# Splitting three weight pieces before the first pass and twelve on GpSimd, ten of them inside it

### What is the reference?

```python
# layer 0: 8 heads of 48, d_ff 1536
q, k, v = split_heads(x @ wq + bq), split_heads(x @ wk + bk), split_heads(x @ wv + bv)
scores = einsum('bhqd,bhkd->bhqk', q, k) * 48 ** -0.5 + adj[:, None]
attn_out = merge(softmax(scores) @ v) @ wo + bo
y = rmsnorm(x + attn_out, alpha1, gamma1)
y = rmsnorm(y + silu(y @ w1 + b1) @ w2 + b2, alpha2, gamma2)
x = layernorm(x + y)
# layer 1: 12 heads of 32
q, k, v = split_heads(x @ Wq + bq), split_heads(x @ Wk + bk), split_heads(x @ Wv + bv)
scores = q @ k^T / sqrt(32) + beta * adj, and -9e15 where adj <= 0
x = layernorm(x + merge(softmax(scores) @ v))
```

### What does the change do?

Only the query, key and value pieces of layer 0 are split before the loop by ScalarE and VectorE; their weights for the first pass are copied from `arena` straight into `wqk` and `wv`, and the split parts are also written to DRAM. The other twelve pieces are split by GpSimd, one after the other, with one raw buffer `R0` and one slot behind the queries and keys in `arena`: two (`wo` and the first quarter of `w1`) before its first pass, ten in it, between the sums on `X` and the first norm. GpSimd's first pass is therefore written out ahead of its loop. SyncE waits for the first of these before it loads `wo`, and for all of them before it loads the feed-forward weights. The DMAs of the constants `rowsc` are issued behind the biases and the first raw piece.

```diff
+        EARLY = 3
+        LATER = [6, *range(7, len(PIECES)), 3, 4, 5]
+        IN_START = 2
...
         @block.sync
         def _(sp):
+            for i in range(EARLY):
+                sp.dma_start(raw[i].rearrange("p (k n) -> p k n", k=KT), PIECES[i][0]).then_inc(raw_in[i], 16)
             for t in range(QT):
                 sp.dma_start(X[:, t, :], x[0, t * P:(t + 1) * P, :]).then_inc(x_in[t], 16)
...
+            for i in range(EARLY):
+
+                sp.wait_ge(w_lo, i + 1)
+                if i < 2:
+                    for u in (i, i + 2):
+                        sp.dma_start(f32(wqk[:, u, :]), f32(split_at(i)[:, u // 2 * 2 * KT * P:(u // 2 + 1) * 2 * KT * P])
+                                     ).then_inc(wqk_in[u], 16)
+                else:
+                    sp.dma_start(f32(wv[:]).rearrange("p h k n -> p (h k n)"), f32(split_at(i))).then_inc(wv_in, 16)
+            for i in range(EARLY):
+                parts = split_at(i).rearrange("p (d n) -> p d n", d=piece_outs(i))
+                for d, dst in enumerate(PIECES[i][2]):
+                    sp.dma_start(dst, f32(parts[:, d, :])).then_inc(split_out, 16)
+            sp.wait_ge(split_out, EARLY_OUT)
...
+                        wait_alone(sp, later_out, later_out_through(0))
                         sp.wait_ge(sum_ready, b * NSTEP + STEPS[0])
                         sp.dma_start(f32(wos[:]).rearrange("p h k n -> p (h k n)"), d_o).then_inc(wo_in, 16)
+                        wait_alone(sp, later_out, later_out_through(len(LATER) - 1))
                         sp.wait_ge(scores_ready, b * NSTEP + STEPS[0])
...
+            def split_later(k):
+
+                i = LATER[k]
+                wait_alone(pool, later_in, 16 * (k + 1))
+                if PIECES[i][1] is not None:
+                    step(nc.gpsimd.tensor_scalar(R0[:], R0[:], PIECES[i][1], None, ALU.mult))
+                if k > 0:
+                    wait_alone(pool, later_out, later_out_through(k - 1))
+                (hi, src), = split_parts(i, 0)
+                (lo, _), = split_parts(i, 1)
+                step(nc.gpsimd.tensor_copy(hi, src))
+                step(nc.gpsimd.tensor_tensor(lo, src, f32(hi), ALU.subtract))
+                if k + 1 < len(LATER):
+                    fetch(k + 1)
+                parts = split_at(i).rearrange("p (d n) -> p d n", d=piece_outs(i))
+                for d, dst in enumerate(PIECES[i][2]):
+                    pool.dma_start(dst, f32(parts[:, d, :])).then_inc(later_out, 16)
...
+            pool.wait_ge(split_out, EARLY_OUT)
+
+            def one_pass(b, first):
                 for u, c, parts in COPIES[0]:
                     copy_stacks(pool, b, 0, u, c, parts, 1)

                 for t in range(QT):
                     nc.gpsimd.tensor_tensor(X[:, t, :], X[:, t, :], bo_b, ALU.add).then_inc(xbo_ready, 1)
+                if first:
+
+                    for k in range(IN_START, len(LATER)):
+                        split_later(k)
                 for t in range(QT):
                     pool.wait_ge(sq_ready, b * 2 * QT + t + 1)
                     inverse_root(pool, b, t + 1, stat[:, t, 0:1], epsr, stat[:, t, 2:3]).then_inc(rms_ready, 1)
...
+            one_pass(0, True)
+            with nc.Fori(1, B, engines=[pool.engine], hint_back_edge=True) as b:
+                one_pass(b, False)
...
         @block.vector
         def _(dve):
-            dve.wait_ge(consts_in, 16 * 8)
-
-            for i in range(NP_):
+            for i in range(EARLY):
                 dve.wait_ge(w_hi, i + 1)
...
             for n in range(KT):
                 lo_unit(dve, 0, 0, n)
+
+            dve.wait_ge(split_out, EARLY_OUT)
+            for u in range(4):
+                dve.wait_ge(wqk_in[u], 16)
+            dve.wait_ge(wv_in, 16)
+            dve.wait_ge(bvb_in, 16 * 2)
```

More of the change, by code:

```diff
@@ L195, in gnn_kernel @@
         first = ExitStack()
-        sb("below_T0", [P, 20 * N], at=first)
+        sb("below_R0", [P, 16 * N], at=first)
+        R0 = sb("R0", [P, KT * D], at=first)
+        sb("below_T0", [P, 4 * N - KT * D], at=first)
         T0 = sb("T0", [P, TS, N], at=first)
@@ L243, in gnn_kernel @@
         w_lo = sem("w_lo")
-        split_out = [sem(f"split_out{i}") for i in range(3)]
+        split_out = sem("split_out")
+        bvb_in = sem("bvb_in")
+        later_in = sem("later_in")
+        later_step = sem("later_step")
+        later_out = sem("later_out")
         x_in = [sem(f"x_in{t}") for t in range(QT)]
@@ L314, in gnn_kernel, with split_at, raw_at @@
             PIECES.append((rows(w2)[:, i * KT:(i + 1) * KT, :], None, [d_ff[f][:, half:2 * half] for f in fs], "tiles"))
-        NP_ = len(PIECES)
         PW = 2 * KT * D
+        EARLY = 3
+        LATER = [6, *range(7, len(PIECES)), 3, 4, 5]
+        IN_START = 2
+        def split_at(i):
+            at = i * PW if i < EARLY else 16 * N + KT * D
+            return arena[:, at:at + PW]
+        def raw_at(i):
+            return raw[i] if i < EARLY else R0[:]
         def split_view(i, part):
-            s = arena[:, (i % 3) * PW:(i % 3 + 1) * PW]
+            s = split_at(i)
             kind = PIECES[i][3]
@@ L328, in raw_view @@
         def raw_view(i):
-            v = raw[i % 3]
+            v = raw_at(i)
             if PIECES[i][3] == "cols":
@@ L338, in split_parts @@
                 return [(dst, src)]
-            heads = raw[i % 3].rearrange("p (k n) -> p k n", k=KT)
+            heads = raw_at(i).rearrange("p (k n) -> p k n", k=KT)
             out_ = []
@@ L346, in split_parts, with later_out_through @@
             return out_
-        def all_split(q):
-            return 16 * sum(piece_outs(j) for j in range(q, NP_, 3))
         def piece_outs(i):
             return len(PIECES[i][2])
-        def outs_before(i):
-            return sum(piece_outs(j) for j in range(i % 3, i + 1, 3))
+        EARLY_OUT = 16 * sum(piece_outs(i) for i in range(EARLY))
+        def later_out_through(k):
+            return 16 * sum(piece_outs(i) for i in LATER[0:k + 1])
         def stack(is_k, h):
@@ L576, in feed_forward @@
             dve = nc.vector
+            dve.wait_ge(consts_in, 16 * 6)
             for k in range(KT, NC * KT):
@@ L730, in _ @@
             nc.gpsimd.memset(epsl, LN_EPS).then_inc(pconst_ready, 1)
[L732 to L735, removed]
             for w, r in enumerate((bq0, bk0)):
@@ L748, in _, with step, fetch @@
             pool.dma_start(betac, beta.partition_broadcast(P)).then_inc(bias_in, 16)
-            pool.wait_ge(consts_in, 16 * 8)
+            for i, r in enumerate((bv0, bv1)):
+                pool.dma_start(bvb[:, i, :], r.partition_broadcast(P)).then_inc(bvb_in, 16)
+            steps = [0]
+            def step(ins):
+                steps[0] += 1
+                ins.then_inc(later_step, 1)
+                wait_alone(pool, later_step, steps[0])
+            def fetch(k):
+                pool.dma_start(R0[:].rearrange("p (k n) -> p k n", k=KT), PIECES[LATER[k]][0]).then_inc(later_in, 16)
+            def split_later(k):
[14 more added lines that the diff above has]
+                    pool.dma_start(dst, f32(parts[:, d, :])).then_inc(later_out, 16)
+            fetch(0)
+            for i, r in enumerate((bo, b2, al1, ga1, al2, ga2)):
+                pool.dma_start(rowsc[:, i, :], r.partition_broadcast(P)).then_inc(consts_in, 16)
+            for k in range(IN_START):
+                split_later(k)
+            pool.wait_ge(consts_in, 16 * 6)
             pool.wait_ge(bias_in, 16 * BIASES)
@@ L752, in _ @@
             pool.wait_ge(pconst_ready, 4)
-            for q in range(3):
-                pool.wait_ge(split_out[q], all_split(q))
-            with nc.Fori(0, B, engines=[pool.engine], hint_back_edge=True) as b:
+            pool.wait_ge(split_out, EARLY_OUT)
+            def one_pass(b, first):
                 for u, c, parts in COPIES[0]:
@@ L812, in _ @@
                                      stat[:, t - 2, 12:13]).then_inc(ln_ready, 1)
+            one_pass(0, True)
+            with nc.Fori(1, B, engines=[pool.engine], hint_back_edge=True) as b:
+                one_pass(b, False)
         @block.scalar
         def _(act):
+            scaled = 0
+            for i in range(EARLY):
+                act.wait_ge(raw_in[i], 16)
+                if PIECES[i][1] is not None:
+                    nc.scalar.mul(raw[i], raw[i], PIECES[i][1]).then_inc(w_scaled, 1)
+                    scaled += 1
+                    act.wait_ge(w_scaled, scaled)
+                for dst, src in split_parts(i, 0):
+                    mm = nc.scalar.copy(dst, src)
+                mm.then_inc(w_hi, 1)
             act.wait_ge(bias_in, 16 * BIASES)
@@ L819, in _ @@
                 nc.scalar.mul(bqk[:, l, 0, :], bqk[:, l, 0, :], float(HD[l]) ** -0.5).then_inc(w_scaled, 1)
-            scaled = 2
-            for i in range(NP_):
[L822 to L831, removed]
+            act.wait_ge(w_scaled, scaled + 2)
             def hi_unit(b, l, n):
```

(13 more changed lines are left out.)

### What does the profiler show before the change?

The page is one execution under the profiler, slowest core; times in us unless marked ns, Lnnn a source line. Parts: engine busy times, 40 slices in busy tenths (PEclk is TensorE's granted clock), DMA queues, the critical chain, the costliest instruction groups (busy, mean ns, idle before and its releaser), DMA issues.

```text
span 4716.3 us, 122959 instructions
## 1 busy us (share of the span) xinstructions
PE 4506.8 (96%) x44044; PEld 3892.4 (83%) x44044; DVE 3090.7 (66%) x5896; ACT 3099.0 (66%) x5901; POOL 1132.6 (24%) x1206
## 2 busy tenths in 40 slices
PE   1999999999999999999999999999999999999998
PEld 1888888888888788887888878888788887888877
DVE  2564876549765597646966469664795548956488
ACT  2663876649675496755967459574695737956388
POOL 1012420224302342023410234102341024310343
PEclk9999999999999999999999999999999999999999
DMA  7131221321203312023120231202312113122131
GB/s 276 48 124 36 62 69 37 119 64 42 74 24 119 70 38 76 24 115 74 40 70 24 115 75 43 71 20 114 81 45 67 54 76 88 48 57 102 38 80 59
DMA packets 112138, 337.09 MB, mean 71 GB/s; under 512 B 20416, under 2 KB 43584, under 8 KB 107968
## 3 DMA queue, kind: packets, MB, share of 16 engines
q1 hardware_dynamic: 101424, 305.66, 20.0%
q0 software_dynamic: 10128, 23.62, 2.4%
HBM read 236.01 MB, written 30.28 MB: 56 GB/s over the span
## 4 chain that ended last, share of the span: by engine, by line
issue 47%; PE 37%; POOL 8%; DMA 3%; DVE 2%; ACT 2%; SPq 1%; POOLq 0%; DVEq 0%; ACTq 0%
PE ps L1179 15%; PE ps L1214 8%; PE ps L1125 7%; POOL stat L528 2%; PE ps L1066 2%; PE ps L1068 2%; PE ps L1067 2%; DMA arena<-stg 1%; POOL O L773 1%; POOL X L762 1%; POOL X L769 1%; POOL stat L526 1%; SPq L412 1%; ACT arena L422 1%; DMA O<-in_L_gnn_w 1%
## 5 line engine op out<-in xcount | busy, mean ns | idle before, releaser
L1017 DVE CUSTOM_DVE_ANT_0 T<-ps,A 128x1024 f32<-128x1024 f32 x1184 | 1431.7, 1221 | 498.6 <-PE ps L1158 478.7
L905 ACT ACTIVATE T<-T,nmax 128x1024 f32<-128x1024 f32 x1264 | 1462.6, 1161 | 18.9 <-DVE nmax L1017 18.8
L1179 PE MATMUL ps<-ident,T 128*128 128x128 f32 x10112 | 1327.2, 276 | 3.3 <-ACT PT L894 3.2
L1179 PEld LDWEIGHTS ps<-ident,T 128*128 128x128 f32 x10112 | 1141.8, 141 | 210.7 <-issue 128.2
L894 ACT COPY PT<-ps 128x512 f32<-128x512 f32 x1280 | 745.0, 583 | 473.3 <-PE ps L1179 471.9
L1214 PE MATMUL ps<-PT,V 128*48 128x128 f32 (+1 forms) x20480 | 875.6, 274 | 0.0
L1214 PEld LDWEIGHTS ps<-PT,V 128*48 128x48 f32 (+1 forms) x20480 | 760.0, 115 | 109.2 <-issue 103.9
L526 POOL TENSOR_TENSOR stat<-stat,small 128x1 f32<-128x1 f32 x256 | 67.6, 264 | 2622.3 <-ACT V L913 2012.8
L1031 DVE COPY PT<-ps 128x512 f32<-128x512 f32 x832 | 571.8, 687 | 114.0 <-PE ps L1179 113.6
L1125 PE MATMUL ps<-arena 96*128 96x512 f32 x1536 | 555.7, 443 | 20.8 <-DVE nmax L1017 18.8
L1158 PE MATMUL ps<-arena 48*128 48x512 f32 x3072 | 424.5, 408 | 0.0
(11 more groups left out here) (112 smaller groups left out, 6401.2 us busy)
## 6 DMA issues: line engine op xcount, KB each, us to landing
arena<-split_ff SPq DMA_DIRECT2D x96, 768.0 KB, 15.1
A<-in_adj SPq DMA_DIRECT2D x120, 512.0 KB, 3.5
wqk<-split_qk SPq DMA_DIRECT2D x100, 384.0 KB, 5.0
wv<-split_v SPq DMA_DIRECT2D x17, 1152.0 KB, 7.3
arena<-stg SPq DMA_DIRECT2D x120, 128.0 KB, 5.9
X<-in_x SPq DMA_DIRECT2D x72, 192.0 KB, 4.4
out<-O SPq DMA_DIRECT2D x64, 192.0 KB, 1.9
arena<-stg SPq DMA_DIRECT2D x160, 64.0 KB, 3.1
```

The lines of the kernel that those rows point to most:

```text
L905: nc.scalar.activation(t_slot(l, s), t_slot(l, s), ACT.Exp, bias=nmax[:, t, h:h + 1], scale=-1.0, accum_out=rsum[:, t, h:h + 1]).then_inc( ...
L1017: nc.vector.tensor_tensor_reduce(t_slot(l, s).rearrange("p (a n) -> p a n", a=2), ps[:, 2 * (s % 2):2 * (s % 2) + 2, :], adj_rows(l, t).re ...
L1179: mm = pe.transpose(ps[:, t_bank(i, part), k * P:(k + 1) * P], t_slot(l, i)[:, kk * P:(kk + 1) * P], ident[:])
```

### How fast was the old version?

| | us |
|---|---|
| median of three executions | 4721.16 (4716.61 to 4721.39) |
| the profiled execution, its own time | 4718.86 |
| its span in the profile | 4716.3 |
| PE busy | 4506.8 (96%) |
| DVE busy / ACT busy / POOL busy | 3090.7 / 3099.0 / 1132.6 |
| DMA | 337.09 MB, mean 71 GB/s |

### What was predicted before the run?

The prediction took the start as bound by DMA-paced weight pieces, with TensorE idle there and busy nearly throughout from 100 us. Its sum was 4721 - 63 + 2 = 4660 us, with 8 in 10 between 4644 and 4690.

### Faster or slower?

Run time went down by 1.3%.

| | before | after |
|---|---|---|
| median of four executions, us | 4720.66 (4716.61 to 4721.39) | 4659.08 (4655.03 to 4663.56) |
| span of the profiled execution, us | 4716.3 | 4652.8 |
| PE busy, us | 4506.8 (96%) | 4508.1 (97%) |
| POOL busy, us | 1132.6 | 1208.0 |
| DMA, MB | 337.09 | 337.09 |

The ratio is 0.9866 (95% interval 0.9854 to 0.9879): the kernel is 61.6 us faster. TensorE does the same work in the same busy time; only idle time went.

A forecast was written before the change was run, and what follows sets the result against it.

The forecast's parts named there:

- the passes unchanged: Passes two to eight of the kernel: forecast not to change.
- What bounds the start: Kernel start: TensorE idle 88.6 us, until 100.03, for ScalarE and VectorE behind 15 pieces whose cadence DMA sets.
- The new end of the start, near 37 us, 63 us gained: Start: about 12 MB at 280 to 410 GB/s takes about 34 us; TensorE's projections begin near 37, 63 earlier.
- The gap: GpSimd's first pass, between sums on X and first root: 145.3 to 324.7 us in the old frame, both ends shifting alike.
- 15 to 16 us a piece, 20 us to spare: GpSimd's ten pieces in the gap: 15 to 16 us each, 150 to 160 in all, 20 us under the gap.
- Contention, 2 us: First attention: contention with VectorE and 18 MB of extra traffic may cost 2 us.
- The other side: GpSimd's ten pieces take 25 us each, end 70 us past the gap; time 4728; slower by over 0.2%: chance 0.04.

### Why was the prediction right?

The prediction was 4660 us: 63 us less at the start, 2 more for contention, the passes unchanged. Measured were 4659.08.

The main cause of the measured 61.6 us: twelve of the fifteen weight pieces no longer pass ahead of the first projections, where full DMA queues set the pace (4.1 to 5.1 us a piece for most, at 406 to 410 GB/s). GpSimd splits two of them beside the start and ten in a gap of 179 us of its first pass. The first pass got through its projections 65.5 us earlier (GpSimd's first sum on X at 72.04 us in place of 137.51). With all fifteen pieces kept ahead and only the loads and waits of the start reordered as in the changed kernel, that sum moved by 7.9 us and the time by 4.2, so 57.6 of the 65.5 belong to the three pieces.

Point by point:

- **What bounds the start.** The prediction said that TensorE is idle there, and that DMA sets the cadence of the pieces. Right: in the kernel with the start merely reordered, the splitting began 15.6 us earlier and TensorE only 7.3 earlier, with the DMA engines full from 40 to 80 us. The Trainium skill, "DMA: Bandwidth & Descriptors" (Specifications), gives 435 GB/s as the ceiling of the fabric; the 408 to 412 GB/s here agree with it.
- **The new end of the start, near 37 us, 63 us gained.** The size was right, 65.5 measured, but not the picture. The prediction let TensorE wait for about 12 MB of traffic and then run. In the trace it starts its projections at 18.46, stops because ScalarE, which has to make its next input, waits 22.78 us for the stores to land at 40.25, and goes on at 45.15. DMA moved 13.6 MB in the first 40 us (289 and 390 GB/s in its halves). With the splits kept apart from the first columns to be written, and so that wait moved, the stop of 9.75 us went and the first root came 8.85 us earlier: the end of the start is set by who waits for the stores, not by the bytes alone. With the first weights loaded from DRAM and not copied straight, TensorE waited and then ran, as the prediction pictured it: it began at 36.03 and didn't stop; GpSimd's first sum on X came 62.9 us earlier than in the kernel before, and only 2.6 later than in the changed one. So the 63 us were right for the pictured start; that the real one came within 3 us of it is in part luck, as it began 17.6 us earlier and lost nearly all of that again.
- **The gap.** 179 us were read from the old trace, on the assumption that both ends shift alike. Right: 79.82 to 258.85 is 179.0 us, and the ends moved 65.5 and 65.9 us.
- **15 to 16 us a piece, 20 us to spare.** The sum was near (14 us), its terms were off. Copy and subtraction were put at 7 us, at least 3 each, from a GpSimd sum of 384 columns at 1 us; they took 1.14 and 2.65. A copy with one input isn't priced by a sum with two. The wait for the store was put at 5 to 6 and was 5.3 to 7.5. The Trainium skill, "GPSIMD Engine Reference" (3.1 Elementwise), has 2.6 cycles an element for two inputs and 1.03 for short bodies bound by the ports, at the 1.2 GHz of its Specifications: 2.5 and 1.0 us for 1152 columns by estimate, and the trace agrees within 0.2 us; the multiplication by a constant, one input too, took 3.14 us and doesn't. The spare time was 50.1 us, not 20: 28 us of repeated subtractions left the time at 4659.03 us, and 113 us of them put the first root 57.9 us late and the time at 4714.36.
- **Contention, 2 us.** None was found. In the same 130 us of attention VectorE was busy 80.69 us against 80.44 while GpSimd worked 63.4 us and DMA moved 151 GB/s in place of 26. The Trainium skill, "GPSIMD Engine Reference" (1. Specifications), warns of contention with VectorE instructions that have two SBUF inputs; VectorE's costliest one here takes an input from PSUM and took 1221 ns on average before and after. That this is why none showed wasn't tested.
- **What took back about 4 us.** The prediction's total was right partly because small misses cancel: the start gave 2.5 us more and the 2 us of contention didn't come, but 3.4 went at the turn to the second pass, a loss that it didn't name. TensorE stood 3.44 us there in place of 1.39 (the profile gives no releaser), and its next eleven matmuls showed 0.63 us in place of 0.39. With the start merely reordered and all splitting left ahead it stood 3.57 us there too, so GpSimd's splitting in the pass isn't the cause. Later passes moved the difference by up to 2.9 us either way.
- **The other side.** As the strongest way to be slower the prediction named a piece of 25 us, which was to carry the ten 70 us past the gap. With four repeated subtractions a piece took 24.6 us on average, and they ended 57.9 us past it, which cost 55. The mechanism holds; the real pieces, at 14 us, are far from it.
- **Placement, which the prediction took for granted.** With all twelve pieces ahead of GpSimd's own copies TensorE stood 94.5 us and the kernel took 4751.36 us, more than before. The engine was idle over the whole first attention, but not at its head, where it holds copies that the last pair of heads needs.

### What carries over to other kernels?

Preparation that only later stages need should leave the start, into a gap of an idle engine: read the gap's two ends from the trace (what the engine does last that others need soon, what it is asked for next) and compare it with the whole cycle of the work, waits for its own stores included. Here such work was free up to the gap's end, past it 57.9 us of delay cost 55, and ahead of the gap it cost more than it saved.

When a first engine starts much earlier, look for the next wait behind it. Here 17.6 us of head start by straight copies were worth 2.6, as ScalarE waited for stores that the same copies had delayed.

### What did the runs show of the hardware?

TensorE's clock at the turn from one pass to the next. TensorE stands there 1.3 to 1.4 us in nearly every pass. In some passes seven or eight matmuls soon behind it, the first ones or those from the fourth to the sixth on, show 0.63 us, and in others all show 0.39 us for the same 128x512 product. In the changed kernel the granted clock was 0.51 over such a stretch (1765.4 to 1768.8 us), the lower of its two levels (1.2 GHz), and 1.00 behind a turn without one (1190.1 to 1194.0), the higher (2.4 GHz). From one pass's first sum on X to the next's the changed kernel's passes took 573.0, 574.1 and 574.4 us without such matmuls and 576.1 to 576.5 with them. They start 0.43 us apart in place of 0.23, so eight of them account for 1.6 of the 2 us. Other kernels show it less clearly: with the first weights loaded from DRAM a pass with seven of them took 574.1 us and one without 575.2. It comes and goes between the passes of one execution, and what decides it wasn't found. The turn that stood 3.44 us, in the timeline of the kernel after:

```profile
613.24 0.79 PE L1126 MATMUL ps<-xT,wqk 128*128 128x512 f32 x1 [3.44 <-issue]
613.83 0.63 PE L1127 MATMUL ps<-xT,wqk 128*128 128x512 f32 x1
614.26 0.63 PE L1128 MATMUL ps<-xT,wqk 128*128 128x512 f32 x1
...
619.26 0.40 PE L1126 MATMUL ps<-xT,wqk 128*128 128x512 f32 x1
```

The idle of 3.4 to 3.6 us ahead of the second pass was there in the changed kernel, in both kernels with repeated subtractions and in the one with only the start reordered, in which GpSimd splits nothing. It was 1.39 in the kernel before and in the other three kernels made from the changed one. What causes it stays open.
